# Two heads on two partition halves: fp32r score stacks, an unrolled group loop, and maxima inside the feed-forward steps

**Profiler page.** How to read it: one execution, slowest core, us unless ns; L and a number is a source line. 1 busy time by engine, 2 the same in 40 slices (tenths; PEclk the granted TensorE clock), 3 DMA queues, 4 the chain that set the end, 5 groups by cost and what they waited for, 6 DMA issues and landing times.

```text
span 694.0 us, 13282 instructions
## 1 busy us (share of the span) xinstructions
PE 619.3 (89%) x3859; PEld 281.4 (41%) x3860; DVE 484.6 (70%) x1194; ACT 366.5 (53%) x505; POOL 140.8 (20%) x204
## 2 busy tenths in 40 slices
PE   4849969999996997899979999978999999999996
PEld 2612127888884332232323333223333324333343
DVE  7599955444442786479738888854888887885684
ACT  2500234555553565366636666653665666677673
POOL 5347792000000177100000000000000003430110
PEclk9855559999997899699969999996999999999898
DMA  7469501111113244111021111020111102202011
GB/s 224 155 214 293 168 26 48 48 46 49 46 43 99 87 120 116 33 34 54 19 71 52 65 55 56 31 59 31 57 60 55 62 25 74 64 1 54 1 32 30
DMA packets 41089, 49.61 MB, mean 71 GB/s; under 512 B 4587, under 2 KB 31355, under 8 KB 40835
## 3 DMA queue, kind: packets, MB, share of 16 engines
q1 hardware_dynamic: 32243, 38.05, 17.6%
q10 hardware_dynamic: 6736, 6.56, 3.1%
q0 software_dynamic: 2048, 4.20, 2.5%
HBM read 33.90 MB, written 14.84 MB: 70 GB/s over the span
## 4 chain that ended last, share of the span: by engine, by line
PE 75%; POOL 7%; issue 6%; DVE 6%; ACT 4%; DMA 2%; SPq 0%; DVEq 0%; ACTq 0%; POOLq 0%
PE psO L791 19%; PE psS L767 17%; PE psM L752 17%; PE psO L1212 5%; POOL slot_x L1028 4%; ACT probs L579 3%; PE psS L1174 3%; PE psS L1175 3%; PE psS L1176 3%; PE psS L772 2%; PE psM L1203 2%; POOL W L1092 2%; DVE junk L664 2%; DMA QA<-mparts 1%; PE psM L706 1%
## 5 line engine op out<-in xcount | busy, mean ns | idle before, releaser
L579 ACT ACTIVATE probs<-psS 128x1024 f32<-128x1024 f32 (+3 forms) x320 | 270.4, 895 | 180.4 <-PE psS L767 95.4
L661 DVE TENSOR_REDUCE mpart<-psM 128x1 f32<-128x512 f32 x384 | 242.3, 684 | 57.8 <-PE psM L752 57.6
L752 PE MATMUL psM<-KB,QB 72*128 72x512 bf16 (+3 forms) x640 | 219.8, 390 | 17.5 <-DVE mpart L664 8.3
L767 PE MATMUL psS<-QA,KA 75*128 75x512 bf16 (+3 forms) x640 | 181.5, 361 | 26.0 <-issue 14.1
L791 PE MATMUL psO<-probs,VA 128*16 128x512 f32 (+3 forms) x1280 | 147.1, 532 | 0.0
L752 PEld LDWEIGHTS psM<-KB,QB 72*128 72x128 bf16 x640 | 55.8, 100 | 197.1 <-DVE mpart L661 87.4
L664 DVE CUSTOM_DVE_ANT_0 junk<-psM,causal 128x128 bf16<-128x128 f32 (+3 forms) x256 | 114.6, 488 | 28.1 <-PE psM L752 26.0
L767 PEld LDWEIGHTS psS<-QA,KA 75*128 75x128 bf16 x640 | 61.0, 101 | 78.6 <-ACT probs L579 21.3
L1318 POOL DMA_INDIRECT W<-slot_y,rt_si x32 | 30.7, 958 | 139.4 <-DMA slot_y<-ff_y 129.9
L1236 DVE TENSOR_TENSOR probs<-probs,psS 128x512 f32<-128x512 f32 x39 | 26.8, 687 | 37.4 <-PE psS L1176 33.2
L772 PE MATMUL psS<-behind,identb 128*128 128x128 bf16 x256 | 51.6, 230 | 0.0
(11 more groups left out here) (165 smaller groups left out, 502.7 us busy)
## 6 DMA issues: line engine op xcount, KB each, us to landing
QB<-qparts SPq DMA_DIRECT2D x19, 288.0 KB
KB<-kparts SPq DMA_DIRECT2D x16, 288.0 KB
KA<-kparts SPq DMA_DIRECT2D x16, 288.0 KB
QA<-qparts SPq DMA_DIRECT2D x16, 288.0 KB
attn_raw<-xnT SPq DMA_DIRECT2D x12, 256.0 KB, 2.4
slot_x<-zeros SPq DMA_DIRECT2D x1, 2496.0 KB, 11.7
ff_xg<-slot_x SPq DMA_DIRECT2D x39, 64.0 KB, 1.8
slot_y<-ff_y SPq DMA_DIRECT2D x39, 64.0 KB, 1.5
```

Source lines behind the costliest of these rows:

```text
L579: nc.scalar.activation(probs[:, q % 2, 2 * p:2 * p + 2, 0:w], psS[:, 2 * p:2 * p + 2, 0:w], ACT.Exp, scale=SCALE).then_inc(s_exp, 1)
L661: nc.vector.tensor_reduce(out=mpart[:, h, i, c:c + 1], in_=psM[:, n % 3, :], axis=AX.X, op=ALU.max).then_inc(m_red, 1)
L752: nc.tensor.matmul(psM[:, n % 3, 0:w], QB[0:SK, i // TC, h, i % TC * P:(i % TC + 1) * P], KB[0:SK, c, h, 0:w], start=True, stop=True).then ...
L767: last = nc.tensor.matmul(psS[:, h, 0:w], KA[0:SKM, j // TC, h, j % TC * P:(j % TC + 1) * P], QA[0:SKM, c, h, first:CW], start=True, stop= ...
```

**Starting point.**

- median of three runs: 696.0 us (694.31 to 700.47)
- span of the profiled execution: 694.0 us
- TensorE busy: 619.3 us (89%)
- VectorE busy: 484.6 us (70%)
- ScalarE busy: 366.5 us (53%)
- GpSimd busy: 140.8 us (20%)
- share of TensorE in the chain that ended last: 75%

**Reference program.**

```python
xn = _layernorm(x)
# attention, per head h (16 heads, d_k = 8), T = 2048
Q, K, V = einsum('bsm,qhkm->qbhsk', xn, w_qkv)
scores = einsum('bhsk,bhtk->bhst', Q, K) / sqrt(8)
scores = where(causal, scores, -inf)
attn = einsum('bhst,bhtk->bhsk', softmax(scores), V)
s = einsum('bsd,md->bsm', concat_heads(attn), w_o)
# experts, 8 of them, 128 -> 512 -> 128, two per token
logits = xn @ gate_w.T
weights, selected = phi_routing(logits)          # top 2 with thresholds
out = sum over e of wte[:, e] * ((silu(xn @ w1[e].T) * (xn @ w3[e].T)) @ w2[e].T)
return x + s * silu(out)
```

**Modification.** Q and K are cut into two parts instead of three, both fp32 words written as fp32r, and the four products of parts stand on 32 partitions. One zero row ahead of them and, for the scores, three rows of the maxima make 33 and 36 rows. Even heads of a group stand on partitions 0 to 63, odd heads on 64 to 127, and both score passes read the same stacks. There is one pair of stacks (Q, K) for even groups and one for odd groups; group 2 is loaded where group 0 was used up. The hardware loops over groups and over feed-forward steps are unrolled. The last stage of group 0's maxima (64 blocks) is put into the feed-forward steps, two a step, in two of the three PSUM banks; the feed-forward's transposes use the third, and its order of work within a step changes. The maxima of groups 1 to 3 are spread over the first 85% of all units. GpSimd loses the third part's subtraction, and its list of work is written out unit by unit.

```diff
-NPART = 3
+NPART = 2
 SK = NPART * NPART * DK
-SKM = SK + NPART
+MPART = 3
+ZR = 1
+SKM = ZR + SK + MPART
+RT = 64
+NU2 = P // RT
...
+FFN_BEFORE = 12
+EARLY_ITEMS = last_block(0, NC - 2) + 1
+FFN_ITEMS = last_block(0, NC - 1) + 1
+PER_STEP = 2
...
+MAX_END = 0.85
+def unit_shares():
+    cost = [unit_columns(*u)[1] + 60 for u in UNITS] * NG
+    total_u, total_i = sum(cost), sum(item_cost(it) for it in ITEMS[FFN_ITEMS:])
...
-        QA = sb("QA", [P, NC, HG, CW], BF16)
-        KA = sb("KA", [P, NC, HG, CW], BF16)
-        QB = sb("QB", [P, NC, HG, CW], BF16)
-        KB = sb("KB", [P, NC, HG, CW], BF16)
+        Q = [sb(f"Q{b}", [P, NC, HG // NU2, CW]) for b in range(2)]
+        K = [sb(f"K{b}", [P, NC, HG // NU2, CW]) for b in range(2)]
...
+        def strip(h, rows):
+            return slice(RT * (h % NU2), RT * (h % NU2) + rows)
...
+            def second_stacks():          # SyncE, at feed-forward step MT
+                set_rows(1)
                 for p in range(NC):
+                    load_k(1, p)
+                    load_q(1, p)
...
+            cut_maxima(0, NC - 1)         # GpSimd
             ffn.pool(pool)
             for n in range(2 * NT):
                 fin.gather(pool, route, slot_y, n)
-            with pool.Fori(0, NG - 1) as g:
-                cut_maxima(g, NC - 1)
-                cut_maxima(g + 1, 0)
...
+            for n, (g, c, j) in enumerate(ALL_UNITS):
+                for k in range(*SHARE[n]):
+                    it = ITEMS[k]
+                    if it[0] == "block" and k == last_block(it[1], it[2] // TC):
+                        cut_maxima(it[1], it[2] // TC)
...
                 w = block_width(i, c)     # TensorE, max_item
-                nc.tensor.matmul(psM[:, n % 3, 0:w], QB[0:SK, i // TC, h, i % TC * P:(i % TC + 1) * P],
-                                 KB[0:SK, c, h, 0:w], start=True, stop=True).then_inc(m_mm, 1)
+                rows = strip(h, ZR + SK)
+                nc.tensor.matmul(bank[:, 0:w], Q[b][rows, i // TC, h // NU2, i % TC * P:(i % TC + 1) * P].bitcast(F32R),
+                                 K[b][rows, c, h // NU2, 0:w].bitcast(F32R), start=True, stop=True).then_inc(m_mm, 1)
...
-                for u in range(2):        # TensorE, scores
-                    h = 2 * p + u
-                    last = nc.tensor.matmul(psS[:, h, 0:w], KA[0:SKM, j // TC, h, j % TC * P:(j % TC + 1) * P],
-                                            QA[0:SKM, c, h, first:CW],
+                for h in (2 * p, 2 * p + 1):
+                    rows = strip(h, SKM)
+                    last = nc.tensor.matmul(psS[:, h, 0:w],
+                                            K[b][rows, j // TC, h // NU2, j % TC * P:(j % TC + 1) * P].bitcast(F32R),
+                                            Q[b][rows, c, h // NU2, first:CW].bitcast(F32R),
                                             start=True, stop=j < TC * c)
-                    if j >= TC * c:
+                if j >= TC * c:
+                    for h in (2 * p, 2 * p + 1):
                         last = nc.tensor.matmul(psS[:, h, 0:P], identb[:, :], behind[:, :], start=False, stop=True)
...
+        if s >= self.EARLY:               # TensorE and VectorE, in each feed-forward step
+            for n in range(*step_items(s)):
+                max_item(n)
```

More of the change, by code:

```diff
@@ L57 @@
 UNIT_AT = {u: q for q, u in enumerate(UNITS)}
-MOUT0 = 16 * NC
+ALL_UNITS = [(g, c, j) for g in range(NG) for c, j in UNITS]
+MTURNS = 2
+MOUT0 = 16 * MTURNS
 NU = len(UNITS)
+KIN, QIN, MIN = 16 * NU2, 16 * NU2, 16 * NU2
+PARTS_IN = 16 * NU2 * (NPART + 1)
+SET_IN = 16 * NU2 * 3
 NPAIR = 2 * NU
@@ L66, in unit_columns, with blocks, maxima_items, turn_at @@
     return first, CW - first
[L69 to L76, removed]
+def blocks(g, s):
+    return [("block", g, i, c, h) for c in range(s + 1) for i in range(s * TC, (s + 1) * TC) for h in range(HG)]
 TURN_LAG = 7
[L83 to L98, removed]
+def maxima_items():
+    items, before = [], None
+    for g in range(NG):
+        for s in range(NC):
+            new = blocks(g, s)
+            items += new if before is None else new[:TURN_LAG] + [("turn", *before)] + new[TURN_LAG:]
+            before = (g, s)
+    return items + [("turn", *before)]
+ITEMS = maxima_items()
+NITEM = len(ITEMS)
+def turn_at(g, s):
+    return ITEMS.index(("turn", g, s))
+def last_block(g, s):
+    return max(n for n, it in enumerate(ITEMS) if it[0] == "block" and it[1] == g and it[2] // TC == s)
 def block_width(i, c):
@@ L106, in item_cost, with step_items, item_bank, bank_before @@
     return block_width(it[2], it[3]) + 200 if it[0] == "block" else 60
[L109 to L115, removed]
+FFN_BEFORE = 12
+EARLY_ITEMS = last_block(0, NC - 2) + 1
+FFN_ITEMS = last_block(0, NC - 1) + 1
+PER_STEP = 2
+def step_items(step):
+    n = EARLY_ITEMS + PER_STEP * (step - 2)
+    return min(n, FFN_ITEMS), min(n + PER_STEP, FFN_ITEMS)
+def item_bank(n):
+    if n < EARLY_ITEMS:
+        return n % 3
+    if n < FFN_ITEMS:
+        return 1 + n % 2
+    return (0, 1 + (FFN_ITEMS - 2) % 2, 1 + (FFN_ITEMS - 1) % 2)[(n - FFN_ITEMS) % 3]
+BANK = [item_bank(n) for n in range(NITEM)]
+def bank_before(n):
+    return max((k for k in range(n) if BANK[k] == BANK[n]), default=-1)
+BEFORE_IN_BANK = [bank_before(n) for n in range(NITEM)]
+MAX_END = 0.85
+def unit_shares():
+    cost = [unit_columns(*u)[1] + 60 for u in UNITS] * NG
+    total_u, total_i = sum(cost), sum(item_cost(it) for it in ITEMS[FFN_ITEMS:])
+    share, n, done_u, done_i = [], FFN_ITEMS, 0, 0
+    for u in cost:
+        done_u += u
         n0 = n
-        while n < len(items) and done_i < total_i * (done_u / total_u - begin) / (end - begin):
-            done_i += item_cost(items[n])
+        while n < NITEM and done_i < total_i * (done_u / total_u) / MAX_END:
+            done_i += item_cost(ITEMS[n])
             n += 1
-        share.append(n - n0)
+        share.append((n0, n))
     return share
[L124 to L135, removed]
+SHARE = unit_shares()
 PIECES = [(c, 0, CW) for c in range(NC - 1)] + [(NC - 1, 0, CW // 2), (NC - 1, CW // 2, CW)]
@@ L239, in build @@
         o_zero = sem("o_zero")
[L240 to L243, removed]
+        k_in = [[sem(f"k_in{b}{p}") for p in range(NC)] for b in range(2)]
+        q_in = [[sem(f"q_in{b}{p}") for p in range(NC)] for b in range(2)]
+        m_in = [[sem(f"m_in{b}{p}") for p in range(NC)] for b in range(2)]
         va_in = sem("va_in")
@@ L259, in build @@
                       .rearrange("p (t e) -> p t e", e=E - 1))
-        halves = [a[:, :, :, :].rearrange("p c h n -> p (c h n)").bitcast(F32) for a in (QA, KA)]
+        halves = [a[:, :, :, :].rearrange("p c h n -> p (c h n)") for a in (Q[1], K[1])]
         ffn = Ffn(nc, sb, sem, probs[:, :, :, :].rearrange("p b h n -> p (b h) n"), route, (W1, W3, W2), halves)
@@ L285, in load_m, with load_k @@
-            def load_m(g, p, done):
-                sp.dma_start(QA[SK:SKM, p, :, :].rearrange("a h n -> a (h n)"),
-                             mparts[p, :, group(g), :].rearrange("a h n -> a (h n)")).then_inc(done, 16)
+            def load_k(g, p):
+                for u in range(NU2):
+                    src = kparts[p, u, :, :, pairs(g), :].rearrange("k a q n -> (k a) (q n)")
+                    sp.dma_start(K[g % 2][RT * u + ZR:RT * u + ZR + SK, p, :, :].rearrange("r q n -> r (q n)"),
+                                 src.unsqueeze(0).to_broadcast([NPART, NPART * DK, HG // NU2 * CW])
+                                 ).then_inc(k_in[g % 2][p], 16)
@@ new lines, in load_q, with load_m @@
+            def load_q(g, p):
+                for u in range(NU2):
+                    src = qparts[p, u, :, :, pairs(g), :].rearrange("b k q n -> (b k) (q n)")
+                    sp.dma_start(Q[g % 2][RT * u + ZR:RT * u + ZR + SK, p, :, :].rearrange("r q n -> r (q n)"),
+                                 src.unsqueeze(1).to_broadcast([NPART * DK, NPART, HG // NU2 * CW])
+                                 ).then_inc(q_in[g % 2][p], 16)
+            def load_m(g, p):
+                for u in range(NU2):
+                    src = mparts[p, :, group(g), :].rearrange("a (q u) n -> a u q n", u=NU2)[:, u, :, :]
+                    sp.dma_start(Q[g % 2][RT * u + ZR + SK:RT * u + SKM, p, :, :], src).then_inc(m_in[g % 2][p], 16)
@@ new lines, in set_rows @@
+            def set_rows(b):
+                for u in range(NU2):
+                    for a in (K[b], Q[b]):
+                        sp.dma_start(a[RT * u:RT * u + ZR, :, :, :].rearrange("a c h (i n) -> a (c h i) n", n=P),
+                                     zeros[0:ZR, :].unsqueeze(1).to_broadcast([ZR, NC * HG // NU2 * TC, P])
+                                     ).then_inc(rows_set[b], 16)
+                    sp.dma_start(K[b][RT * u + ZR + SK:RT * u + SKM, :, :, :].rearrange("a c h (i n) -> a (c h i) n", n=P),
+                                 minus_one[:, :].unsqueeze(1).to_broadcast([MPART, NC * HG // NU2 * TC, P])
```

(206 more changed lines are left out.)

391 lines of the change are left out of this document (105 added, 286 removed).

**Predicted.** TensorE was taken to bound the kernel from 225 to 672 us, with VectorE the limit afterwards. 696 - 77 - 13 + 50 + 18 - 3 = 671, taken as 662 us, 8 in 10 between 625 and 708.

**After the run.** Change in run time: +33.7%.

| | before | after |
|---|---|---|
| median | 695.69 us (694.31 to 700.47) | 932.18 us (929.72 to 934.83) |
| ratio | | 1.337, 95% interval 1.331 to 1.343 |
| span of the profiled execution | 694.0 us | 928.0 us |
| TensorE busy | 619.3 us | 832.1 us |
| VectorE busy | 484.6 us | 480.9 us |

A forecast was written before the change was run, and what follows sets the result against it.

The forecast's parts named there:

- TensorE would need about 310 us in the attention: Attention, 225 to 672 us: overlapping heads cut TensorE to about 310 us; VectorE limits at about 370 us, 77 less.
- Neighbouring heads overlap: Score passes in the attention: two heads on two halves of the partitions may overlap as the value matmuls do in strips.
- The strongest way to slower: Attention: strips don't overlap, two fp32r weight loads per pair eat the saving; loop about 412 us, kernel about 711 us.
- The standstill at the first turn: Some 15 us into the attention: TensorE waits about 50 us for GpSimd, which cuts group 1's first maxima after 32 gathers.
- The passage into the attention: Between feed-forward and loop: group 0's stacks stay resident, so the 16 us there shrink by about 13.
- Two maxima a step: Feed-forward steps: two more maxima each, and the switches around them, add about 18 us.
- the front gains 3: Front of the kernel: the dropped third parts save about 3 us.
- The sum: Whole kernel: all terms together give 671 us, taken as 662 because stores may land sooner and the stall be shorter.

**Why the prediction was wrong.**

The kernel went from 695.69 to 932.18 us; forecast was 662 us, with 0.70 for faster. The main cause is TensorE's clock: it fell to 1.2 GHz in a wait at the entry into the attention and stayed there instead of returning to 2.4 GHz, because the two score passes contracted 33 and 36 partitions instead of 72 and 75. Filling the strips up to 61 and 64 rows with zeros, which leaves TensorE's instructions and their order as they are, brought the clock from 0.50 to 0.99 and the time to 731.8 us, so about 200 of the 236.5 us lost are the clock's. From the other side, the kernel before with 33 and 36 rows contracted, and only the exponential's scale cut beside that, went from 0.94 to 0.51 in the attention and took 1035.2 us.

- *TensorE would need about 310 us in the attention, VectorE would become the limit, and the stretch would lose 77 us.* This step failed, and twice. It took TensorE's times from rows at full clock and assumed that clock for matmuls of half the rows. In the changed kernel TensorE was busy 542.7 of 546 us at half clock, and the value matmuls, untouched, went from a mean of 540 to 920 ns. And with the clock restored and the standstill taken away, TensorE was still busy 388.6 us and the stretch took 406 us instead of 447: 41 us won, not 77. VectorE's work was estimated rightly, 303.2 us against "some 300". It did not limit the whole stretch (303.2 of 406 us), but in the full unit with four maxima that was looked at it was busy for all 2.69 us (91% in the median of 23 such units).
- *Neighbouring heads overlap.* Right in the mechanism, too large in size. A full unit with four maxima went from 2.83 to 2.69 us at full clock. The first pair of scores takes 0.29 us instead of 0.44, but single maxima wait for VectorE, and the last of them stands 0.43 us ahead of the value matmuls instead of 0.31, with a weight load of 0.18 us that starts with its matmul, where one of 0.10 us started 0.22 us ahead. The Trainium skill, TensorEngine Tiling (Array Packing), "Key Properties", says that a switch of tiling mode, as against a switch of tile, drains TensorE. The 0.43 us do not contradict it, but the kernel before switches at that point too, from the full array to column strips, and no run here took the switches away.
- *The strongest way to slower: strips that do not overlap, because two fp32r weight loads per pair take what the matmuls save, 711 us (its own terms add up to 713).* It named the wrong danger: pairs do overlap, and the clock was not among the rivals. The loads did become dearer, from a mean of 100 to 201 ns for the maxima and from 101 to 191 ns for the scores with the strips filled.
- *The standstill at the first turn, about 50 us.* Right: TensorE stood 36.3 us at the transpose of group 1's first maxima, whose cutting GpSimd does only after 32 gathers, after 11.6 us of waiting for group 1's stack. With the cutting put ahead of the gathers the changed kernel took 893.2 us, 39 less, and at full clock that was worth 39.4 us as well. It is not what kept the clock down: without it the clock was 0.50 all the same.
- *The passage into the attention shrinks by 13 us.* It did not come. Of those 16 us the feed-forward's last products took almost 8 (to 216.8 us), and only 5.6 were a wait for group 0's stack. That wait went, but TensorE then waited 11.6 us for the next group's stack, whose maxima now come first.
- *Two maxima a step lengthen the feed-forward by about 18 us, and the front gains 3.* Right in kind for the steps, too small: from the first to the last of their matmuls into psO they took 107.3 us before (109.4 to 216.8) and 134.4 us after (113.6 to 248.0), 27 more. The front began them 4.2 us later, not 3 earlier.
- *The sum.* Without its 50 us of standstill the forecast's sum is 621 us; with the clock restored and the standstill removed the kernel takes 692.4 us, 0.991 (0.988 to 0.994) of the one before. So even as it was meant, the change gives 1%: in the profiles the attention takes 41 us less, but it starts at 262 us instead of 225, which takes 37 back.

The Trainium skill, TensorE: Matmul & The Clock Gate, "Part 1: The HAM clock gate", describes a throttled default from which activity releases the engine, and advises under "Why this matters for your kernels" to keep TensorE busy without gaps. The two levels and the falls in waits agree with the rows. Busy time alone does not: TensorE was busy 542.7 of 546 us, and the clock stayed at half; here the measurement decides.

**What to carry to other kernels.**

Before a matmul is made to contract fewer partitions, count what the granted clock is worth in that stretch: a change of type, strips or operands that halves the rows in use can cost the clock of every other matmul beside it, though the profile shows the engine fully busy. If rows fall out, try to fill them with zeros and look at the clock; here a fill by GpSimd was far cheaper than many short copies. Where pairs are to make TensorE faster, look at one unit of the loop for the engine that frees its banks: an engine busy for 75% of the whole stretch was busy for all of such a unit. And when work is moved ahead of an in-order engine's queue, look at what that queue does first: a cut of maxima that takes GpSimd about a microsecond, behind 32 gathers, held TensorE for 36 us.

**What the runs showed of the hardware.**

- TensorE busy for 99% of 546 us was granted 1.2 GHz throughout, and 2.4 GHz (0.99 over 340 us) in the same sequence of instructions with rows added to the contraction. The added rows multiply zeros, so they add no information to the result, only rows in use.
- The clock fell to half in waits of TensorE in every kernel here: 8.4 us in the loop of the kernel before, 11.6 us in the changed kernel, 11.4 us with the strips filled. With 72 and 75 rows it was back at 0.96 in the 480 to 500 us stretch, with 61 and 64 at 1.00 from 290 us; with 33 and 36 it stayed at 0.50 for over 540 us.
- The clock came back by itself in the changed kernel some 8 us after the last of the maxima (0.50 until 864 us, 0.96 in the 12 us behind it), with scores of 36 rows still running beside the value matmuls over 128.
- The feed-forward kept full clock (0.98) with two maxima of 33 rows in each of its steps.
- Writing 29 rows of 16 KB in each of four strips, by copies of 512 bytes, made TensorE wait 101 us for the loads behind them. With GpSimd's fills instead (3.5 us each for 128 partitions of 16 KB) that wait was 11.0 us, about what the changed kernel has (11.6); the feed-forward began 4 to 7 us later.
- A weight load of 128 columns took a mean of 101 ns in bf16 (75 rows) and 191 ns in fp32r (64 rows).
